# Cross-attention, FFN and attention on one core: the filling part loads wk and a group's context first, and the groups move one place

## The edit

The sync queue issues wk and the contexts of group 0 first, then the masks and x; wq goes to ScalarE's queue, behind wv. On TensorE K and V of batch 0 and K of group 0 come in front of batch 0's q, and V of group 0 directly behind it. In the step the pieces of groups 1 and 2 move one place forward: K of group 2 stands in front of the weighting by V, V of group 2 in front of the q of batch 1. ScalarE's and VectorE's lists follow.

```diff
--- before.py
+++ after.py
@@ -294,12 +294,12 @@
             def load_keys(b, p):
                 sp.dma_start(keys[p][:, :], ctx_d[bass.ds(b, 1)].rearrange("o k d -> k (o d)")).then_inc(keys_loaded[p], 16)
 
-            sp.dma_start(wq[:, :, :], wq_d).then_inc(wq_loaded, 16)
+            sp.dma_start(wk[:, :, :], wk_d).then_inc(wk_loaded, 16)
+            load_group(0, range(4))
+            sp.dma_start(pair_rows[:, :], pair_rows_d).then_inc(masks_loaded, 16)
+            sp.dma_start(max_rows[:, :], max_rows_d).then_inc(masks_loaded, 16)
             for c in range(CHUNKS):
                 sp.dma_start(xT[0][:, c, :], xT_d[0, :, c, :]).then_inc(first_x_loaded[c], 16)
-            sp.dma_start(pair_rows[:, :], pair_rows_d).then_inc(masks_loaded, 16)
-            sp.dma_start(max_rows[:, :], max_rows_d).then_inc(masks_loaded, 16)
-            load_group(0, range(4))
             sp.dma_start(wo[:, :], wo_d).then_inc(wo_loaded, 16)
             sp.dma_start(w1T[:, :, :], w1T_d).then_inc(w1_loaded, 16)
             sp.dma_start(ident[:, :], ident_d).then_inc(small_loaded, 16)
@@ -471,23 +471,23 @@
                                    q_stack[0:PAIR_ROWS, 2 * half:2 * half + 2, :].bitcast(fp32)).then_inc(q_stacked, 1)
 
             act.dma_start(early_keysT[:, :, :], ctxT_d[0]).then_inc(early_keysT_loaded, 16)
-            act.dma_start(wk[:, :, :], wk_d).then_inc(wk_loaded, 16)
             act.dma_start(wv[:, :, :], wv_d).then_inc(wv_loaded, 16)
+            act.dma_start(wq[:, :, :], wq_d).then_inc(wq_loaded, 16)
+            round_first_k()
+            act.wait_ge(ones_set, 1)
+            copy_first_v()
             act.wait_ge(wq_loaded, 16)
             nc.scalar.copy(wq_hi[:, :, :], wq[:, :, :]).then_inc(wq_split, 1)
             for c in range(CHUNKS):
                 act.wait_ge(first_x_loaded[c], 16)
                 nc.scalar.copy(xT_hi[:, c, :], xT[0][:, c, :]).then_inc(first_x_rounded, 1)
-            act.wait_ge(ones_set, 1)
+            round_group_k(0)
             act.wait_ge(masks_loaded, 32)
-            round_first_k()
             stack_q(0)
-            copy_first_v()
-            round_group_k(0)
+            copy_group_v(0)
             act.wait_ge(w1_loaded, 16)
             for c in range(CHUNKS):
                 nc.scalar.copy(w1T_hi[:, c, :], w1T[:, c, :]).then_inc(w1_rounded, 1)
-            copy_group_v(0)
 
             def step(pair, p, has_late=True, has_early=True, first=False, has_next=True):
                 b = 2 * pair + p
@@ -552,23 +552,23 @@
                 if has_late:
                     for c in range(3):
                         relu(c)
+                else:
+                    round_group_k(1)
                 if has_early:
                     stack_maxima()
                 if has_late:
                     relu(3)
                 if has_early:
-                    for i in range(4):
+                    for i in range(HEADS):
                         exp(i)
                     if not has_late:
-                        round_group_k(1)
-                    for i in range(4, HEADS):
-                        exp(i)
+                        copy_group_v(1)
+                        round_group_k(2)
                     part_evens()
                 if not has_late:
-                    copy_group_v(1)
                     for c in range(CHUNKS):
                         round_w2(c)
-                    round_group_k(2)
+                    copy_group_v(2)
                 if has_late:
                     round_keys()
                 if has_early:
@@ -576,7 +576,6 @@
                     round_attn(1)
                 if not has_late:
                     stack_q(a + 1)
-                    copy_group_v(2)
                     round_group_k(3)
                 if not has_early:
                     for half in range(2):
@@ -600,12 +599,6 @@
 
         @block.vector
         def _(dve):
-            dve.wait_ge(wq_split, 1)
-            nc.vector.tensor_tensor(wq_lo[:, :, :], wq[:, :, :], wq_hi[:, :, :].bitcast(fp32), SUB).then_inc(wq_split, 1)
-            for c in range(CHUNKS):
-                dve.wait_ge(first_x_rounded, c + 1)
-                nc.vector.tensor_tensor(xT_lo[:, c, :], xT[0][:, c, :], xT_hi[:, c, :].bitcast(fp32), SUB).then_inc(first_x_split, 1)
-
             def split_wo():
                 dve.wait_ge(wo_loaded, 16)
                 nc.vector.tensor_copy(wo_hi[:, :], wo[:, :]).then_inc(wo_split, 1)
@@ -633,6 +626,12 @@
                                             q_stack[0:PAIR_ROWS, pair_, :].bitcast(fp32), SUB).then_inc(q_split, 1)
 
             split_first_k()
+            dve.wait_ge(wq_split, 1)
+            nc.vector.tensor_tensor(wq_lo[:, :, :], wq[:, :, :], wq_hi[:, :, :].bitcast(fp32), SUB).then_inc(wq_split, 1)
+            for c in range(CHUNKS):
+                dve.wait_ge(first_x_rounded, c + 1)
+                nc.vector.tensor_tensor(xT_lo[:, c, :], xT[0][:, c, :], xT_hi[:, c, :].bitcast(fp32), SUB).then_inc(first_x_split, 1)
+            split_group_k(0)
             split_wo()
             split_q(0)
 
@@ -743,8 +742,6 @@
                         maxima(i)
                 if has_late:
                     split_h(0)
-                else:
-                    split_group_k(0)
                 if has_early:
                     for i in range(4, HEADS):
                         maxima(i)
@@ -770,10 +767,12 @@
                     half_out(0, 1)
                     half_out(1, 1)
                     return
+                if not has_late:
+                    split_group_k(1)
                 if has_next:
                     round_x()
                 if not has_late:
-                    split_group_k(1)
+                    split_group_k(2)
                 if has_late:
                     x2(0)
                     x2(1)
@@ -791,7 +790,6 @@
                 split_attn(0)
                 split_attn(1)
                 if not has_late:
-                    split_group_k(2)
                     split_q(a + 1)
                     split_group_k(3)
                 if has_late:
@@ -875,11 +873,12 @@
 
             pe.wait_ge(wk_loaded, 16)
             project_first_k()
-            pe.wait_ge(wq_split, 2)
-            project_q(0, range(CHUNKS), first_batch=True)
             pe.wait_ge(wv_loaded, 16)
             project_first_v()
             project_group_k(0)
+            pe.wait_ge(wq_split, 2)
+            project_q(0, range(CHUNKS), first_batch=True)
+            project_group_v(0)
 
             def step(pair, p, has_late=True, has_early=True, first=False, has_next=True):
                 b = 2 * pair + p
@@ -1055,20 +1054,20 @@
                 if has_late:
                     up(1)
                 else:
-                    project_group_v(0)
+                    project_group_k(1, range(0, 2))
                 if has_early:
                     for i in range(4, HEADS):
                         rank(i)
                 if has_late:
                     up(2)
                 else:
-                    project_group_k(1, range(0, 2))
+                    project_group_k(1, range(2, 4))
                 if has_early:
                     transpose_maxima()
                 if has_late:
                     up(3)
                 else:
-                    project_group_k(1, range(2, 4))
+                    project_group_v(1, range(0, 2))
                 if not has_early:
                     down_first_half()
                     down(0, 1)
@@ -1089,13 +1088,13 @@
                 if has_late:
                     down(0)
                 else:
-                    project_group_v(1, range(0, 2))
+                    project_group_v(1, range(2, 4))
                 for i in range(4, HEADS):
                     score(i)
                 if has_late:
                     down(1)
                 else:
-                    project_group_v(1, range(2, 4))
+                    project_group_k(2)
                 weigh_values(0)
                 weigh_values(1)
                 if has_late:
@@ -1103,9 +1102,8 @@
                     down(3)
                     late_scores(range(CHUNKS))
                 else:
-                    project_group_k(2)
+                    project_group_v(2)
                     project_q(a + 1, range(CHUNKS))
-                    project_group_v(2)
                     project_group_k(3)
                 for c in range(CHUNKS):
                     project_out(c)
```

## The program it belongs to

```
def layer0(Q, K, V, W_q, W_k, W_v, W_o, w1, b1, w2, b2):   # K = V = ctx
    Qh, Kh, Vh = (Q @ W_q), (K @ W_k), (V @ W_v)            # in heads of 16
    attn = softmax(einsum('bqhd,bkhd->bhqk', Qh, Kh) / sqrt(16))
    X = Q + einsum('bhqk,bkhd->bqhd', attn, Vh) @ W_o
    return relu(X @ w1.T + b1) @ w2.T + b2 + X
def layer1(H, ctx):
    return H + softmax(H @ ctx.T) @ ctx
result = layer1(layer0(x, ctx, ctx, ...), ctx)
```

## The kernel as it stood

| | |
|---|---|
| median of 3 runs (lowest, highest) | 704.56 us (703.24, 704.72) |
| profiled execution, its own time | 705.42 us |
| its span in the profile | 703.3 us |
| TensorE busy (PE) | 688.4 us, 98% |
| VectorE busy (DVE) | 464.6 us, 66% |
| ScalarE busy (ACT) | 369.0 us, 52% |
| GpSimd busy (POOL) | 198.7 us, 28% |
| TensorE busy between 62 and 100 us, and between 100 and 660 us | 38.00 of 38.00 us, 559.64 of 560.00 us |

### Profiler output for the unedited kernel

The page is one execution under the profiler, slowest core; times in us unless marked ns, Lnnn a source line. Parts: engine busy times, 40 slices in busy tenths (PEclk is TensorE's granted clock), DMA queues, the critical chain, the costliest instruction groups (busy, mean ns, idle before and its releaser), DMA issues.

```text
span 703.3 us, 10926 instructions
## 1 busy us (share of the span) xinstructions
PE 688.4 (98%) x3708; PEld 557.7 (79%) x3708; DVE 464.6 (66%) x743; ACT 369.0 (52%) x713; POOL 198.7 (28%) x164
## 2 busy tenths in 40 slices
PE   5999999999999999999999999999999999999896
PEld 5898787878878787887878788787878878787786
DVE  5474675848667584867768486776848676684723
ACT  5665355564636456463645656364655636465231
POOL 2751323223032323313232331313232131320200
PEclk9999999999999999999999999999999999999998
DMA  9843130401313040121304012130401213020101
GB/s 319 302 135 103 32 135 18 144 17 36 119 31 133 17 135 24 44 108 31 133 17 145 19 50 97 31 133 17 147 17 62 87 30 133 18 89 0 59 17 61
DMA packets 35950, 57.16 MB, mean 81 GB/s; under 512 B 14281, under 2 KB 23129, under 8 KB 33753
## 3 DMA queue, kind: packets, MB, share of 16 engines
q1 hardware_dynamic: 35497, 56.11, 24.3%
q10 hardware_dynamic: 432, 0.77, 0.3%
HBM read 36.40 MB, written 20.46 MB: 81 GB/s over the span
## 4 chain that ended last, share of the span: by engine, by line
PE 97%; DMA 1%; DVE 1%; ACT 0%; issue 0%; ACTq 0%
PE late L820 18%; PE late L822 18%; PE late L821 18%; PE late L1014 8%; PE early L928 4%; PE early L909 4%; PE early L820 3%; PE early L822 3%; PE early L821 3%; PE odds L820 2%; PE odds L822 2%; PE odds L821 2%; PE evens L940 2%; PE odds L940 2%; PE late L858 2%; PE late L871 2%
## 5 line engine op out<-in xcount | busy, mean ns | idle before, releaser
L393 POOL TENSOR_TENSOR xT_lo<-xT,xT_hi 128x512 fp32r<-128x512 f32 x60 | 75.6, 1291 | 241.8 <-DVE xT_hi L647 241.8
L423 POOL TENSOR_TENSOR x1T_lo<-x1T,x1T_hi 128x512 fp32r<-128x512 f32 x64 | 83.3, 1333 | 153.9 <-ACT x1T_hi L550 153.9
L820 PE MATMUL late<-x1T_hi,w1T_hi 128*128 128x512 f32 x256 | 102.4, 400 | 0.1
L822 PE MATMUL late<-x1T_hi,w1T_lo 128*128 128x512 f32 x256 | 100.9, 394 | 0.0
L821 PE MATMUL late<-x1T_lo,w1T_hi 128*128 128x512 f32 x256 | 100.9, 394 | 0.0
L820 PE MATMUL late<-hT_hi,w2T_hi 128*128 128x512 f32 (+1 forms) x248 | 98.7, 398 | 0.0
L505 ACT ACTIVATE hT<-late,b 128x512 f32<-128x512 f32 x64 | 44.0, 688 | 101.9 <-PE late L822 101.6
L822 PE MATMUL late<-hT_hi,w2T_lo 128*128 128x512 f32 (+1 forms) x248 | 97.1, 392 | 0.0
L821 PE MATMUL late<-hT_lo,w2T_hi 128*128 128x512 f32 (+1 forms) x248 | 96.8, 390 | 0.0
L658 DVE TENSOR_TENSOR hT_lo<-hT,hT_hi 128x512 fp32r<-128x512 f32 x64 | 44.0, 687 | 74.9 <-ACT hT_hi L506 74.9
L666 DVE SCALAR_TENSOR_TENSOR x2T<-late,b,x1T 128x512 f32<-128x512 f32 (+1 forms) x62 | 44.6, 720 | 57.6 <-PE late L822 57.6
(11 more groups left out here) (181 smaller groups left out, 1274.5 us busy)
## 6 DMA issues: line engine op xcount, KB each, us to landing
outT_dram<-outT SPq DMA_DIRECT2D x64, 256.0 KB, 2.2
xT<-xT_dram SPq DMA_DIRECT2D x15, 1024.0 KB, 5.7
late_keysT<-ctxT_dram SPq DMA_DIRECT2D x17, 240.0 KB, 2.6
keys<-ctx_dram SPq DMA_DIRECT2D x16, 240.0 KB, 3.1
k_stack<-k_kept SPq DMA_DIRECT2D x90, 30.0 KB, 1.8
v_ones<-v_kept SPq DMA_DIRECT2D x15, 120.0 KB, 2.0
x1T<-ctxT_dram SPq DMA_DIRECT2D x6, 240.0 KB, 5.9
xT<-xT_dram SPq DMA_DIRECT2D x4, 256.0 KB, 7.0
```

The lines of the kernel that those rows point to most:

```text
L393: nc.gpsimd.tensor_tensor(xT_lo[:, c, :], xT[p][:, c, :], xT_hi[:, c, :].bitcast(fp32), SUB).then_inc(x_split, 1)
L423: nc.gpsimd.tensor_tensor(x1T_lo[:, c, :], x1T[:, c, :], x1T_hi[:, c, :].bitcast(fp32), SUB).then_inc(x1_split, 1)
L820: nc.tensor.matmul(out, w_hi, m_hi, start=first and n == 0, stop=False)
L822: result = nc.tensor.matmul(out, w_lo, m_hi, start=False, stop=last and n == len(pairs) - 1)
```

## Measured

The kernel needs nearly the same time, 0.25% more.

| | before | with the change |
|---|---|---|
| median (22 runs each) | 704.37 us (702.89 to 705.65) | 705.65 us (703.58 to 707.83) |
| ratio | | 1.0025, 95% interval 1.0017 to 1.0034 |
| profiled execution, its own time | 705.42 us | 705.29 us |
| its span | 703.3 us | 703.4 us |
| first store of batch 0's output begins | 92.38 us | 93.64 us |

The ratio stands for 1.2 to 2.4 us, the medians lie 1.28 us apart. So the comparison goes by a fixed point early in the trace.

What follows compares the result with a forecast made beforehand. TensorE's idle time in the filling part was taken to set the time: last low part 2.3 us later, small stalls of about 0.2 us gone, sum 2.1 us slower. Forecast 706.7 us, range 704.9 to 708.5 us.

Steps and rivals of the forecast that it cites:

- the time moves only with what the filling part does: Whole kernel: after the filling part TensorE never stops, so only idle time added or removed in the filling changes the time.
- Start gain of 0.4 us: Kernel start: context lands near 10.05 us, the first projections end near 16.5 us, 0.4 us added for slow matmuls; gain 0.4 us.
- The q had been taken to follow group 0's K without a wait: Kernel start: K of four batches and one q take 6.47 us, as before, so the set ends near 16.5 us.
- K of group 2 in front of the weighting: Filling part: this K, 3.49 us, moves the end of the weighting by V from 34.27 to about 37.3 us.
- The chain from the weighting to the last low part: Off TensorE, merge through GpSimd's low parts: 20.3 us before, some 0.7 us less now; last low part near 56.9 us, 2.3 later.
- TensorE ready for `up` at 51.8 us: End of filling: TensorE ready near 51.8 us, before 52.24, then waits for four low parts 1.25 us apart.
- Small stalls of about 0.2 us: Filling part: small present stalls, about 0.2 us, go away.
- The strongest way to the other side: Context lands by 8.5 us, x1 no longer queues behind q stacking: 2 us start gain, 703.5 us; over 0.2% faster, chance 0.08.

## Afterwards

### Why the prediction was right

The direction and the mechanism were right, and the time, 705.65 us, lies in the lower part of the stated range: 2.1 us slower had been forecast, 1.3 us is what the medians and the traces give. One term was mis-sized, the gain at the start, and with it the times that follow from it.

The main cause of the measured outcome. The change puts the whole K of group 2 in front of the weighting by V of batch 0. What follows the weighting on the other engines (merge, reciprocals, attention, q stacking, which lays batch 1's q out for the ranking, group 3's K, x1, low parts of x1) takes 19.6 us and ends in the first `up`, which TensorE reaches early: its list behind the weighting is shorter by that same K. In the kernel before, TensorE came to the first `up` at 52.24 us, and only the fourth low part, ready at 54.56 us, held it up, by 0.5 us. With the change it is there at about 50.65 us, 1.6 us earlier, and the fourth low part is ready at 55.84 us, 1.28 us later. From ready to the end of that `up` TensorE needs 6.1 us in place of 3.2, so 1.6 us gained and 2.9 us lost leave 1.3 us. Shown by this: with x1 put ahead of the q stacking and of group 3's K, the changed kernel took 702.81 us, and the kernel before with the same reordering 704.75 us (703.87 us for the kernel before in the same series). Once the chain is out of the way, the change gains 1.9 us; with the chain in place it loses 1.3 us. And with half of group 2's K put back behind the weighting alone, the kernel took 704.21 us, 0.34 us above the kernel before in place of 1.28.

Point by point:

- That the time moves only with what the filling part does: right. The first store of batch 0's output came 1.26 us later (92.38 to 93.64 us), the medians differ by 1.28 us. In the other kernels too, the shift of the first store and that of the median agree within 0.1 us (−1.16 and −1.06 us with the changed kernel and x1 first, 0.85 and 0.88 us with the kernel before and x1 first, each against the kernel before). The forecast took it to be TensorE's idle time; matmuls at half pace at the start count as well. And TensorE does stop again in the last steps, for 4.0 us in all, in both kernels alike.
- Start gain of 0.4 us: the step that was mis-sized; it was 1.74 us (17.34 to 15.60 us). The forecast had the context land when x had, near 10.05 us, because it takes x's place in the queue and has nearly its size. It was there by 8.17 us. Between 3 and 8 us the transfers moved 394 GB/s with the context in front and 293 GB/s with x in front; with x put in front again in the changed kernel they moved 310 GB/s, its parts took 7.2 us from issue to landing where the contexts had taken 5.1, and the context came at 12.7 us. The place in a queue doesn't give the landing time alone; what is moved counts too. That the 2 KB rows of x, taken out of rows of 8 KB, are the reason, against a context that lies in one piece, fits both runs but was not separated from other differences of the two arrays.
- The q had been taken to follow group 0's K without a wait. It waited 0.4 us for the low part of x's second chunk by the waits, and some 0.25 us before its first matmul, as x now lands later (first cast at 10.02 us). These waits, and the V of batch 0, which now runs at half pace (1.80 us in place of 1.03), took back part of the larger gain.
- K of group 2 in front of the weighting, 3.49 us: right in size. The weighting ended at 36.28 us, 2.0 us later than before, where 3.0 us had been forecast. The larger start gain takes 1.3 us off; some 0.3 us went to small waits between the start and the weighting (15.60 to 36.28 us, against 17.34 to 34.27 us before plus 3.49 us). With half of that K moved behind it again, the weighting ended at 34.71 us.
- The chain from the weighting to the last low part: 19.6 us forecast (20.3 less 0.7), 19.56 us measured (36.28 to 55.84 us).
- TensorE ready for `up` at 51.8 us, held there until the last low part at 56.9 us: it was ready near 50.65 us, and the last low part came at 55.84 us. They are 1.2 and 1.1 us early, for the reasons just given.
- Small stalls of about 0.2 us that would go: no sign of them. The last low part came 1.28 us later, and the ranking behind the first `up` started 1.28 us later.
- The strongest way to the other side asked for a context by 8.5 us and for a chain that shortens because x1 no longer queues behind the q stacking. The first half came true. The second did not: x1 could have started at 46.1 us and started at 49.44 us. Made to happen by putting x1 first it gave 702.81 us. The 703.5 us named for it don't follow from the start gain of 2 us beside them (704.56 less 2 is 702.6 us); as a gain on the kernel before they are 1.06 us, and 1.06 us was measured (703.87 to 702.81 us), but there the new wait of 0.8 us behind the reordering is in it, so the agreement is luck.

### What to carry to other kernels

When a piece of work on the bound engine is moved ahead of the instruction that releases a long chain on the other engines, it delays that chain by its whole length and takes the cover away behind it. So count both: when the chain's end comes, and how much the bound engine still has to do until then. If the second falls below the first, move the pieces or shorten the chain before moving loads, since a gain at the start only reaches the end if no other chain closes first; and in that chain look first for work that merely stands in front by program order.

### What the runs showed that was not expected

**One load moves faster than another of nearly the same size in the same place.** 293 GB/s from 3 to 8 us with x in the front place, 394 GB/s with the context, and 147 GB/s between 8 and 9 us of the changed kernel, when the context had landed and x was the next in the queue. In the place behind the difference is smaller or none: there x took 6.2 us from issue to landing (7.0 us in the same kernel with x1 first) and the context 6.1.

**The clock near the end differs from execution to execution.** After the waits of the last steps (near 660 and 695 us) TensorE's clock sometimes falls. These are the stretches of the kernel before and of the changed kernel with x1 first; the number behind the five engines is the granted clock.

```profile
660.00:665.00 5.00, 3.58 (x12) 2.70 (x13) 2.86 (x5) 1.71 (x4) 4.81 (x4) 0.75 0.01 2
665.00:670.00 5.00, 5.00 (x21) 4.03 (x20) 1.76 (x3) 0.49 (x1) 0.00 (x0) 0.91 0.55 207
...
696.00:700.00 4.00, 3.08 (x14) 2.64 (x12) 1.11 (x2) 0.37 (x1) 0.00 (x0) 0.58 0.19 66
```

```profile
660.00:665.00 5.00, 4.08 (x18) 3.31 (x19) 3.47 (x6) 1.18 (x3) 3.68 (x3) 1.00 0.30 113
665.00:670.00 5.00, 5.00 (x23) 4.08 (x22) 0.69 (x1) 1.67 (x3) 0.00 (x0) 1.00 0.26 97
```

In the first, matmuls of 512 columns start up to 0.43 us apart in place of 0.23: the ten from 662.08 us on take 3.98 us to the start of the eleventh (666.06 us), against 2.3 us, which costs about 1.7 us. 0.43 and 0.23 us are the two levels, 1.2 and 2.4 GHz. Ahead of 662 us the engine had waited 0.4 and 1.4 us in both kernels alike, and in the second of them the clock stayed at full there. The changed kernel's execution fell there too (0.83 from 660 to 670 us). At the end it is otherwise: there the kernel before and the changed kernel with x1 first both fell (0.58 and 0.50 from 696 to 700 us; matmuls of 256 columns start 0.21 us apart in place of 0.12), and the changed kernel kept the full clock (1.00). Such falls are as large as the whole effect of this change, and single executions of the kernel before spread over 2.8 us (702.89 to 705.65 us). In its other series of 25, the four with a mean granted clock of 1.000 took 702.81 to 703.46 us and the seven with 0.993 took 705.22 to 705.89 us.

This leaves one thing open. Six of the 22 executions of the changed kernel had a mean granted clock of 0.991 and took 707.25 to 707.83 us; none of the 25 of the kernel before was under 0.993. With them the means of the two kernels lie 1.7 us apart, the medians 1.3, and the account above doesn't cover the rest. Whether the change makes such falls more likely was not tested.

The Trainium skill, "TensorE: Matmul & The Clock Gate", section "What's actually happening", says that the array's clock is gated by default and released by activity; the trace agrees, with the half pace at the start (in the changed kernel with x in front, 32 matmuls behind a wait of 3 us took 5.62 us in place of 3.83) and at these two places. The granted clock of the rows from 3 to 8 us reads 1.00 even so, while the first eight matmuls of 120 columns took 1.8 us from the first start to the next instruction's (4.55 to 6.38 us) and eight at full pace take 0.9 (36.15 to 37.04 us of the kernel before); so at the start the pace has to be read from the starts.

**The profiled spans hid the change.** 703.3 and 703.4 us, with 1.26 us between the kernels at 93 us. A fixed point in front of the places where the clock may fall gave the difference; the ends of two single executions did not. It isn't free of noise either: at the ranking the start of the kernel before with x1 first was 0.35 us later than that of the kernel before though it had begun 0.4 us earlier; its first matmuls ran longer at half pace.
